# Attention sums: strips of 14 heads gathered into four stacks by DMA and turned at once, in place of small matmuls after each pass

### Which function is being tuned?

```python
def attention(Q, K, V, mask, Wq, bq, Wk, bk, Wv, bv, Wo, bo):   # Q: 1024x128, K = V = context: 6404x128
    q, k, v = split_heads(Q @ Wq + bq), split_heads(K @ Wk + bk), split_heads(V @ Wv + bv)   # 16 heads of 8
    logits = einsum('bhqd,bhkd->bhqk', q, k) / sqrt(8) + mask * -1e9
    ctx = einsum('bhqk,bhkd->bhqd', softmax(logits, axis=-1), v)
    return join_heads(ctx) @ Wo + bo

x = x + attention(layernorm(x), ctx, ctx, mask, ...)
x = x + experts0(layernorm(x), ...)
x = x + coattention(layernorm(x), ctx, ...)
x = x + experts1(layernorm(x), ...)
```

### What was edited?

The strips of the first 14 heads are no longer added after each pass. SyncE's queue copies the four strips of a pass (9 rows x 512 f32 each) from `acc_sb` into four stacks, at rows 9h to 9h+8 for head h; the stacks lie in buffers that attention leaves idle (`xn`, `xnT`, `turned`, `x_nat`). `acc_sb` is used in two halves, one for even and one for odd passes. In pass 28, in the fourth and the seventh step, `turn_stack` adds the four stacks and turns them by 16 matmuls with the identity into one bank, and `copy_stack` moves 14 heads to `osum` at once. The last two heads go as before.

```diff
--- before.py
+++ after.py
@@ -39,6 +39,7 @@
 RING = 8
+STACKED = 14
 ...
+def side_entries(n):
+    sums_or_turn = 4 * STEP_TILES if n >= 2 * STACKED else None
+    second_turn = 7 * STEP_TILES if n == 2 * STACKED else None
+    shift = 11 * STEP_TILES if n < PASSES - 1 else None
+    return [t for t in (sums_or_turn, second_turn, shift) if t is not None]
+
+
 def place_pass(n):
-    return STEPS + 1 + KT * n + max(n - 1, 0) + n
+    return STEPS + 1 + KT * n + sum(len(side_entries(m)) for m in range(n))
 
 
 def place_score(n, t):
-    return place_pass(n) + t + (1 if n >= 1 and t >= 4 * STEP_TILES else 0) + (1 if n < PASSES - 1 and t >= 11 * STEP_TILES else 0)
+    return place_pass(n) + t + sum(1 for side in side_entries(n) if t >= side)
+
+
+def place_turn(half):
+    return place_pass(2 * STACKED) + (7 * STEP_TILES + 1 if half else 4 * STEP_TILES)
 
 
 def place_sums(n):
@@ -89,7 +103,7 @@
 def place_shift(n):
     if n == 0:
         return SHIFT0
-    return place_pass(n - 1) + 11 * STEP_TILES + (1 if n >= 2 else 0)
+    return place_pass(n - 1) + 11 * STEP_TILES + len(side_entries(n - 1)) - 1
 
 
 def fills_of(n, buffers):
@@ -145,6 +159,9 @@
         acc_sb = sb("acc_sb", [P, TOKENS])
         osum = sb("osum", [P, TT, HEADS, DV])
         sel = sb("sel", [P, STRIP])
+        acc_of = [acc_sb[:, i * HALF:(i + 1) * HALF] for i in range(2)]
+        stacks = [xn[:, :, :].rearrange("p t n -> p (t n)"), xnT[:, :], turned[:, :],
+                  x_nat[:, :, :].rearrange("p t n -> p (t n)")]
         zeros = sb("zeros", [P, BANK], BF16)
         w_q, w_k, w_v, w_o = (sb(n, [P, DIM]) for n in ("w_q", "w_k", "w_v", "w_o"))
         cols = sb("cols", [P, 16])
@@ -248,6 +265,7 @@
         k_loaded = [sem(f"k_loaded{i}") for i in range(3)]
         q_loaded = [sem(f"q_loaded{i}") for i in range(3)]
         shift_loaded = [sem(f"shift_loaded{i}") for i in range(3)]
+        stacked = [sem(f"stacked{i}") for i in range(2)]
         wit_loaded = [sem(f"wit_loaded{i}") for i in range(4)]
 
         gate_up_loaded, down_loaded = ([sem(f"{n}_loaded{i}") for i in range(RING)] for n in ("gate_up", "down"))
@@ -343,6 +361,15 @@
             for h in range(1, 3):
                 load_keys(h, 0, KPAD, k_loaded[h])
 
+            def stack_strips(n):
+                h, half = n // 2, n % 2
+                sp.wait_ge(S["acc_copied"], n + 1)
+                if n == 0:
+                    sp.wait_ge(S["res_ready"], 1)
+                for j in range(4):
+                    sp.dma_start(stacks[j][h * DV:(h + 1) * DV, half * HALF:(half + 1) * HALF],
+                                 acc_of[half][j * STRIP:j * STRIP + DV, :]).then_inc(stacked[half], 16)
+
             for n in range(PASSES - 1):
                 if n:
                     sp.wait_ge(S["score_ready"], place_pass(n))
@@ -350,6 +377,8 @@
                         load_queries(n + 2)
                     if n % 2 == 0 and n // 2 + 2 < HEADS:
                         load_keys(n // 2 + 2, 0, KPAD, k_loaded[(n // 2 + 2) % 3])
+                if 1 <= n <= 2 * STACKED:
+                    stack_strips(n - 1)
                 load_shift(n + 1)
                 if n == PASSES - 2:
                     for i in range(4):
@@ -663,8 +692,19 @@
                 wait_bank(place)
                 pe.wait_ge(S["acc_copied"], n + 1)
                 for t in range(HT):
-                    last = pe.matmul(ps[:, place % RING_BANKS, t * DV:(t + 1) * DV], acc_sb[:, t * P:(t + 1) * P], sel[:, 0:DV],
+                    last = pe.matmul(ps[:, place % RING_BANKS, t * DV:(t + 1) * DV], acc_of[n % 2][:, t * P:(t + 1) * P], sel[:, 0:DV],
                                      start=True, stop=True)
+                last.then_inc(S["score_ready"], 1)
+
+            def turn_stack(half):
+                place, rows = place_turn(half), STACKED * DV
+                wait_bank(place)
+                pe.wait_ge(stacked[half], 64 * STACKED)
+                for t in range(HT):
+                    for j in range(4):
+                        last = pe.matmul(ps[:, place % RING_BANKS, t * rows:(t + 1) * rows],
+                                         stacks[j][0:rows, half * HALF + t * P:half * HALF + (t + 1) * P], ident[0:rows, 0:rows],
+                                         start=(j == 0), stop=(j == 3))
                 last.then_inc(S["score_ready"], 1)
 
             def score_step(n, s):
@@ -683,8 +723,10 @@
                     score_step(n, s)
                     if s == 0 and n:
                         weigh_step(n - 1, STEPS - 1)
-                    if s == 3 and n:
+                    if s == 3 and n > 2 * STACKED:
                         sums(n - 1)
+                    if s in (3, 6) and n == 2 * STACKED:
+                        turn_stack(s // 6)
                     if s == 10 and n + 1 < PASSES:
                         turn_shift(n + 1)
                     if s == 1 and n:
@@ -998,13 +1040,21 @@
 
             def copy_acc(n):
                 act.wait_ge(S["weighed"], KT * (n + 1))
-                act.copy(acc_sb[:, 0:HALF], ps[:, 7, :]).then_inc(S["acc_copied"], 1)
+                if 2 <= n < 2 * STACKED + 2:
+                    act.wait_ge(stacked[n % 2], 64 * (n // 2))
+                act.copy(acc_of[n % 2], ps[:, 7, :]).then_inc(S["acc_copied"], 1)
 
             def copy_sums(n):
                 h, half, place = n // 2, n % 2, place_sums(n)
                 act.wait_ge(S["score_ready"], place + 1)
                 act.copy(osum[:, half * HT:(half + 1) * HT, h, :],
                          ps[:, place % RING_BANKS, 0:HT * DV].rearrange("p (t d) -> p t d", d=DV)).then_inc(S["exp_done"], 1)
+
+            def copy_stack(half):
+                place, rows = place_turn(half), STACKED * DV
+                act.wait_ge(S["score_ready"], place + 1)
+                act.copy(osum[:, half * HT:(half + 1) * HT, 0:STACKED, :].rearrange("p t h d -> p t (h d)"),
+                         ps[:, place % RING_BANKS, 0:HT * rows].rearrange("p (t r) -> p t r", t=HT)).then_inc(S["exp_done"], 1)
 
             def exponentials(n, s):
                 for k in range(key_tiles_of(s)):
@@ -1026,8 +1076,10 @@
                     exponentials(n, s)
                     if s == 0 and n:
                         copy_acc(n - 1)
-                    if s == 3 and n:
+                    if s == 3 and n > 2 * STACKED:
                         copy_sums(n - 1)
+                    if s in (3, 6) and n == 2 * STACKED:
+                        copy_stack(s // 6)
                     if s == 10 and n + 1 < PASSES:
                         copy_shift(n + 1)
             copy_acc(PASSES - 1)
```

### Where does the old version spend its time?

How to read it: one execution, slowest core, us unless ns; L and a number is a source line. 1 busy time by engine, 2 the same in 40 slices (tenths; PEclk the granted TensorE clock), 3 DMA queues, 4 the chain that set the end, 5 groups by cost and what they waited for, 6 DMA issues and landing times.

```text
span 1905.3 us, 29628 instructions
## 1 busy us (share of the span) xinstructions
PE 1738.1 (91%) x9717; PEld 726.1 (38%) x9718; DVE 1304.9 (68%) x1782; ACT 1143.8 (60%) x2299; POOL 112.6 (6%) x324
## 2 busy tenths in 40 slices
PE   3579999999999999999999999998699899998495
PEld 1242222222222222222222322222566577777253
DVE  4458888888888887888888888871466555564453
ACT  2227777777777777777777777778244466563131
POOL 2110000000000000000000000000000000000232
PEclk8569999999999999999999999999699899998698
DMA  3003102102012021021020110003011000000275
GB/s 106 12 16 38 20 5 23 14 12 22 7 20 23 3 24 20 5 24 14 12 22 8 19 22 3 4 1 124 16 36 36 10 1 0 0 0 1 89 230 157
DMA packets 58662, 56.98 MB, mean 30 GB/s; under 512 B 15641, under 2 KB 54889, under 8 KB 56681
## 3 DMA queue, kind: packets, MB, share of 16 engines
q1 hardware_dynamic: 50355, 46.73, 12.8%
q0 software_dynamic: 2432, 6.30, 1.1%
q10 hardware_dynamic: 5760, 2.49, 0.5%
HBM read 31.61 MB, written 6.37 MB: 20 GB/s over the span
## 4 chain that ended last, share of the span: by engine, by line
PE 82%; SPq 6%; issue 5%; DVE 3%; ACT 3%; DMA 0%; POOL 0%; ACTq 0%; POOLq 0%; DVEq 0%
PE ps L654 21%; PE ps L647 20%; PE ps L581 17%; PE ps L782 4%; PE ps L801 4%; SPq L306 4%; PE ps L744 3%; PE ps L721 3%; PE ps L790 2%; ACT probs L1016 1%; PE ps L666 1%; SPq L301 1%; PE ps L894 1%; PE ps L533 1%; PE ps L593 1%
## 5 line engine op out<-in xcount | busy, mean ns | idle before, releaser
L1215 DVE TENSOR_REDUCE step_max<-ps 128x2 f32<-128x1024 f32 (+1 forms) x832 | 963.3, 1200 | 261.7 <-PE ps L581 261.7
L1016 ACT ACTIVATE probs<-ps 128x512 f32<-128x512 f32 x1632 | 843.5, 604 | 297.3 <-PE ps L647 297.2
L581 PE MATMUL ps<-kbufs,qbufs 75*128 75x512 bf16 (+1 forms) x1664 | 495.8, 381 | 53.2 <-DMA kbufs<-k_parts 53.2
L647 PE MATMUL ps<-qbufs,kbufs 78*128 78x512 bf16 x1632 | 501.2, 382 | 7.3 <-ACT probs L1016 5.5
L654 PE MATMUL ps<-probs,v 128*9 128x512 f32 x3264 | 435.1, 595 | 0.0
L647 PEld LDWEIGHTS ps<-qbufs,kbufs 78*128 78x128 bf16 x1632 | 123.8, 96 | 542.9 <-ACT probs L1016 414.4
L581 PEld LDWEIGHTS ps<-kbufs,qbufs 75*128 75x128 bf16 x1664 | 163.1, 99 | 212.3 <-DMA kbufs<-k_parts 46.9
L1343 DVE COPY probs<-ps 128x512 f32<-128x512 f32 (+1 forms) x104 | 69.7, 671 | 92.1 <-PE ps L790 92.1
L801 PE MATMUL ps<-kbufs,probs 128*128 128x128 f32 (+1 forms) x816 | 109.9, 278 | 0.1
L654 PEld LDWEIGHTS ps<-probs,v 128*9 128x9 f32 x3264 | 49.4, 88 | 154.4 <-ACT probs L1016 128.3
L1069 ACT COPY k_parts<-ps 128x512 f32<-128x512 f32 (+1 forms) x104 | 59.1, 569 | 81.6 <-PE ps L782 80.8
(11 more groups left out here) (216 smaller groups left out, 954.7 us busy)
## 6 DMA issues: line engine op xcount, KB each, us to landing
kbufs<-k_parts SPq DMA_DIRECT2D x135, 102.0 KB
kbufs<-in_ctx_dram SPq DMA_DIRECT2D x6, 1024.0 KB, 9.3
v<-L_ffn_routed_gate_w_dram SPq DMA_DIRECT2D x40, 128.0 KB, 2.9
v<-n_L_ffn_routed_up_w_dram SPq DMA_DIRECT2D x40, 128.0 KB, 3.7
v<-L_ffn_routed_down_w_dram POOLq DMA_DIRECT2D x40, 128.0 KB, 4.0
qbufs<-q_parts SPq DMA_DIRECT2D x288, 8.0 KB
kbufs<-in_L_ffn_We_dram SPq DMA_DIRECT2D x62, 64.0 KB, 1.9
xs_sorted<-zeros SPq DMA_DIRECT2D x1, 2560.0 KB, 16.9
```

Source lines behind the costliest of these rows:

```text
L581: last = pe.matmul(ps[:, 3 + t, 0:w], qbuf[n % 3][0:ROW_SHIFT, t * P:(t + 1) * P], kbuf[h % 3][0:ROW_SHIFT, s * BANK:s * BANK + w], start= ...
L647: pe.matmul(ps[:, place % RING_BANKS, :], kbuf[(n // 2) % 3][0:ROWS, t * P:(t + 1) * P], qbuf[n % 3][0:ROWS, :], start=True, stop=True).th ...
L1016: act.activation(probs[:, u % SLOTS, :], ps[:, place % RING_BANKS, :], ACT.Exp, scale=SCALE)\
L1215: dve.tensor_reduce(step_max[:, n % 2, 2 * pair:2 * pair + 2, s], ps[:, 3 + 2 * pair:5 + 2 * pair, 0:w], AX.X, ALU.max)\
```

### How long did it take before?

| | before |
|---|---|
| median of 3 runs | 1907.53 us (1905.79 to 1909.1) |
| profiled execution | 1906.9 us, its span 1905.3 us |
| TensorE matmul (PE) busy | 1738.1 us, 91% |
| TensorE weight load (PEld) busy | 726.1 us, 38% |
| VectorE (DVE) busy | 1304.9 us, 68% |
| ScalarE (ACT) busy | 1143.8 us, 60% |
| granted TensorE clock, mean | 0.944 |

### Faster or slower?

Run time went down by 0.74%.

The change takes 1893.72 us (median of 4 runs, 1890.86 to 1895.49) against 1907.78 us before: 14.06 us less, a ratio of 0.9926 with a 95% interval of 0.9908 to 0.9943. The profiled execution took 1892.02 us with a span of 1890.4 us, 14.9 us under the span before. TensorE is 91% busy as before; in the stretch from 190 to 1300 us both traces have a granted clock of 1.00, the level of 2.4 GHz.

What follows compares the result with a forecast made beforehand. The prediction took TensorE to bound the kernel where the change acts. From 1907.5 us it took 21.8 us for the removed sums and added 7.1 us for two turns: 1892.8 us, range 1887 to 1899.

Steps and rivals of the forecast that it cites:

- the difference of two steps: Mid-attention on TensorE: step with small sums 3.60 us, ordinary step 2.82; sums cost 0.78 us a pass, 21.8 in 28.
- The removed copies on ScalarE are off the path: In attention, ScalarE waits for scores, so removing its copies of the sums was given no saving of its own.
- The turns cost 7.1 us: Pass 28: two turns, 64 instructions, priced at 0.89 us per eight expert-stage instructions, add 7.1 us on the path.
- The strip copies fit in front of the shift rows: SyncE's queue, pass with key loads: four issues, 6.6 us at 1.64 each, fit the 11.9 us before the shift rows.
- part of them fills gaps that the ring of banks leaves anyway: In the attention step with sums: why eight instructions spanning 1.04 us cost only 0.78 us of the end time.

### Why was the prediction right?

The main cause of the 14 us is TensorE's own time: in 28 passes four small f32 matmuls went out of a sequence in which TensorE is idle for only some 0.10 us of a step of 2.82 us, worth 0.79 us a pass, and two turns of 16 matmuls came back, worth 7.14 us. 28 x 0.795 = 22.3 us (passes of 36.60 us in place of 37.395), less 7.14, is 15.1 us, and attention became 15.13 us shorter in the trace. Both halves were run alone. The change without its turns took 1887.00 us against 1893.72 us, with attention 22.28 us shorter than before in the trace; the stacks and turns added to the kernel before, with its sums kept, took 1913.91 us against 1907.39 us.

- **TensorE bounds the stage, so the cost of the sums can be read as the difference of two steps.** Right. The price from 3.60 - 2.82 us was 0.78 us; the passes show 0.795 us. The forecast of 1892.8 us was 0.9 us from the median, which is closer than runs that spread over 4.6 us can confirm; 14.7 us forecast against 15.1 us in the trace is the better comparison.
- **The removed copies on ScalarE are off the path.** Right, and now shown: with one of the four matmuls left, but ScalarE's copy and its place among the three banks kept, a pass took 36.72 us, 0.12 us above a pass without sums. The copy, its place and one matmul together cost no more than that.
- **The turns cost 7.1 us, priced from eight instructions of nearly that form in the expert stage (0.89 us).** Right: 7.14 us. Nothing of a turn falls into a wait, and nothing is made up for later.
- **The strip copies fit in front of the shift rows.** Right: with the copies and with the sums kept, passes stayed at 37.38 to 37.41 us. The room was smaller than the 11.9 us read from the trace before: in the same pass of the change 10.85 us lie between the key loads and the shift rows, the copies are issued in 5.6 us of them, and 5.2 us remain. Two of the four issues took 2.0 us each right behind the key loads, longer than the 1.64 us allowed for them, and the two others 0.70 us.
- **The sums' 1.04 us cost only 0.78 us because "part of them fills gaps that the ring of banks leaves anyway".** The figure was right, the reason mostly not. The 1.04 us is the span of the weight-load rows, the first of which overlaps the matmul before it; from start to start (601.15 to 602.03, where the weighing begins), four matmuls advance by 0.88 us. Passes with none, one, two and four of them took 36.60, 36.72, 36.95 and 37.39 us: 0.22 us for each, less only 0.10 us once, which is what lay idle between the last maxima and the weighing. The 0.42 us that the profile puts before the weighing's weight loads is no such gap: it is idle time of the weight load while the matmuls before it still stream. It is no wait for the exponential that the profile names either: the four exponentials that the weighing at 604.85 uses end at 601.89 (599.83 + 2.06). The rows, from the trace before:

```profile
599.83 2.06 ACT L1016 ACTIVATE probs<-ps 128x512 f32<-128x512 f32 x4 [0.75 <-PE ps L647]
...
600.72 0.60 PE L581 MATMUL ps<-kbufs,qbufs 75*128 75x512 bf16 x2
...
601.15 0.95 PE L666 MATMUL ps<-sel,acc_sb 128*128 128x9 f32 x8
...
604.85 0.12 PEld L654 LDWEIGHTS ps<-probs,v 128*9 128x9 f32 x8 [0.42 <-ACT probs L1016]
```

What stays open is why those 0.10 us are idle after a matmul with 126 or 512 moving columns and not after one with nine. The last 1 us between the trace's 15.1 and the medians' 14.06 lies within the runs' spread, and was not followed.

### What carries over to other kernels?

Where one engine runs back to back, price an insertion from the distance of its neighbours with and without it, not from the length of its rows, and do the same for what replaces it; here both prices held to a few hundredths of a us. Here a small f32 matmul with nine moving columns cost as much as one with 126, so it paid to gather many small ones into few wide ones: two turns at 7.14 us replace the sums of 28 passes at 0.795 us. By these two prices it would pay from nine passes on (7.14 / 0.795), an estimate that no run tested. The DMA copies that did the gathering were free here; the last of them was out of the queue 5.2 us before the shift rows behind it were ready, and no run shows what the copies cost when that room is used up.

### What did the runs show of the hardware?

An f32 matmul with 128 weight columns took 0.22 us from start to start with nine moving columns (0.88 us for four) and 0.223 us with 126. As each shows as two instructions with a weight load apiece, one of them takes 0.11 us in either case. The Trainium skill, TensorE: Matmul & The Clock Gate, section LDWEIGHTS (loading the stationary operand), says that a weight load takes its number of columns over 1.2 in nanoseconds, whatever the number of rows; 128 columns give an estimate of 107 ns, and the distance of 0.11 us agrees. The rows of these loads in the trace before are longer, 0.19 us each, and overlap one another. With nine moving columns the weight load is the likely limit; that is argued, since no run changed its width, and for 126 columns the runs don't tell the load from the columns.

Idle time before a weight load was no idle time of the matmuls here: 0.42 us stood before the weighing's loads, and only some 0.10 us of it could be filled.
